# Graph attention on one core: natural row order, the normalise moved to VectorE, and another order of the last tile's mixing

### What is the reference?

```python
hw = hidden[None, :, :] * W[:, None, :]
e = jnp.einsum('knd,md->knm', hw, hidden) + b[:, None, None]
e = leaky_relu(e, 0.2)
alpha = jnp.where(adj == 1, e[0], -9e15)      # adj == 2, 3, 4 would take e[1..3]
alpha = softmax(alpha, axis=-1)
out = layernorm(x + alpha @ hidden)           # mean and variance over 128, eps 1e-5
```

### Which lines change?

Rows are taken in natural order: tile i holds rows 128i to 128i + 127, so a partition's pieces of x are single rows of 512 B, and the mask reads its integers without a step. GpSimd keeps the power (`deviation`); the subtraction and multiplication of each tile go to VectorE, in a slot 32 units behind the tile's first scores (two earlier for the tile before the last). In the last tile the two turned units are mixed after the fourth and the fifth of the six others, not after the sixth. The tail's slots are the same numbers, written otherwise.

```diff
-    x_rows = x_d.rearrange("(a p b) d -> p a b d", p=P, b=2)
-    adj_rows = adj_d.rearrange("(a p b) m -> b p a m", p=P, b=2)
-    out_rows = out_d.rearrange("(a p b) d -> b p a d", p=P, b=2)
+    x_rows = x_d.rearrange("(a b p) d -> p a b d", p=P, b=2)
+    adj_rows = adj_d.rearrange("(a b p) m -> b p a m", p=P, b=2)
+    out_rows = out_d.rearrange("(a b p) d -> b p a d", p=P, b=2)
...
-                nc.gpsimd.tensor_scalar(in_blocks(mask[:, s, cols]), in_rows(adj[:, s, cols]), -1.0, BIG,
+                nc.gpsimd.tensor_scalar(mask[:, s, cols], adj[:, s, cols], -1.0, BIG,
                                         ALU.add, ALU.mult).then_inc(mask_ready, 1)
...
-            def normalise(i, s):
+            def deviation(i, s):
                 pool.wait_ge(eps_added, i + 1)
                 nc.gpsimd.tensor_tensor(rstd[:, s:s + 1], var_eps[:, s:s + 1], minus_half[:, :],
                                         ALU.pow).then_inc(rstd_ready, 1)
-                pool.wait_ge(rstd_ready, i + 1)
-                if not first(i, 2):
-                    pool.wait_ge(stored[s], 8 * (i - s))
-                settled(pool)
-                nc.gpsimd.tensor_scalar(normed[:, s, :], y[:, s, :], mean_var[:, s, 0:1], rstd[:, s:s + 1],
-                                        ALU.subtract, ALU.mult).then_inc(norm_ready, 1)
...
                     mix_unit(i, g)
-                    if g == UNITS - 1:
+                    if g == UNITS - 1 and not is_last(i):
                         mix_turned(i, off % 2, 0)
+                    if is_last(i) and g == UNITS - 3:
+                        mix_turned(i, off % 2, 0)
+                    if is_last(i) and g == UNITS - 2:
+                        for n in range(1, TURNED):
+                            mix_turned(i, off % 2, n)
...
+        NORM_LAG = MIX_LAG + 17
...
+            def do_norm(j, r):
+
+                for i, slot in ((TILES - 2, -2), (2 * j + back(r, NORM_LAG)[0], 0)):
+                    off, u = back(r, NORM_LAG + slot)
+                    if u or 2 * j + off != i or not exists(i) or (slot == 0 and i == TILES - 2):
+                        continue
+                    s = i % 2
+                    dve.wait_ge(rstd_ready, i + 1)
+                    if not first(i, 2):
+                        dve.wait_ge(stored[s], 8 * (i - s))
+                    nc.vector.tensor_scalar(normed[:, s, :], y[:, s, :], mean_var[:, s, 0:1], rstd[:, s:s + 1],
+                                            ALU.subtract, ALU.mult).then_inc(norm_ready, 1)
...
                     do_tail(j, r, 4)
+                    do_norm(j, r)
                     do_masked(j, r)
```

More of the change, by code:

```diff
@@ L72, in ps @@
             return ctx.enter_context(nc.psum_tensor(name, shape, dt))
[L74 to L80, removed]
         def sem(name):
@@ L254, in wait_probT, with is_last @@
                 eng.wait_ge(mixed, UNITS * (k // UNITS_T) + k % UNITS_T + 1)
+        def is_last(tile):
+            return isinstance(tile, int) and tile == TILES - 1
         def exists(tile):
@@ L416, in pair @@
                         if c == 1 and exists(i - 3):
-                            normalise(i - 3, 1 - s)
+                            deviation(i - 3, 1 - s)
                         if exists(i + 1):
@@ L426, in _ @@
                 pair(j)
-            normalise(TILES - 1, 1)
+            deviation(TILES - 1, 1)
             pool.wait_ge(flag_ready, 1)
@@ L545, in mix @@
                     mix_unit(i, g)
-                    if g == UNITS - 1:
+                    if g == UNITS - 1 and not is_last(i):
                         mix_turned(i, off % 2, 0)
+                    if is_last(i) and g == UNITS - 3:
[3 more added lines that the diff above has]
+                            mix_turned(i, off % 2, n)
                 for n in range(1, TURNED):
                     off, u = back_t(j, r, MIX_LAG + UNITS + n - 1)
-                    if u == 0 and exists(2 * j + off):
-                        mix_turned(2 * j + off, off % 2, n)
+                    i = 2 * j + off
+                    if u == 0 and exists(i) and not is_last(i):
+                        mix_turned(i, off % 2, n)
             def mix_block(m, hi, lo, begin, end):
@@ L568, in mix_unit @@
                     last = mix_block(g * BLOCKS + k, probT_hi[:, n, P * k:P * k + P], probT_lo[:, n, P * k:P * k + P],
-                                     g == TURNED and k == 0, False)
+                                     g == TURNED and k == 0,
+                                     is_last(i) and g == UNITS - 1 and k == BLOCKS - 1)
                 last.then_inc(mixed, 1)
@@ L577, in mix_turned @@
                     last = mix_block(m, turned[:, s, m, :], turned[:, s, TURNED * BLOCKS + m, :],
-                                     False, m == TURNED * BLOCKS - 1)
+                                     False, not is_last(i) and m == TURNED * BLOCKS - 1)
                 last.then_inc(mixed, 1)
@@ L734, in exp_chunk @@
                 cols = slice(max(HALF * c, TURNED * BANK), HALF * c + HALF)
-                if cols.start == cols.stop:
+                if cols.start >= cols.stop:
                     return
@@ L966, in do_tail @@
             def do_tail(j, r, step):
-                off, u = back_0(j, r, MIX_LAG + (9, 9, 9, 10, 11, 11)[step])
+                off, u = back_0(j, r, MIX_LAG + TURNED + (7, 7, 7, 8, 9, 9)[step])
                 i = 2 * j + off
@@ L1105, in _ @@
                         tmp = [adj[:, 1, n * BANK:n * BANK + BANK].bitcast(f32) for n in range(3)]
-                        own(nc.vector.tensor_copy(in_blocks(a), in_rows(adj[:, 0, cols])))
+                        own(nc.vector.tensor_copy(a, adj[:, 0, cols]))
                         own(nc.vector.tensor_scalar(tmp[0], a, 1.0, NEG, ALU.is_lt, ALU.mult))
```

### Where does the old version spend its time?

How to read it: one execution, slowest core, us unless ns; L and a number is a source line. 1 busy time by engine, 2 the same in 40 slices (tenths; PEclk the granted TensorE clock), 3 DMA queues, 4 the chain that set the end, 5 groups by cost and what they waited for, 6 DMA issues and landing times.

```text
span 477.7 us, 11280 instructions
## 1 busy us (share of the span) xinstructions
PE 447.3 (94%) x3649; PEld 325.2 (68%) x3649; DVE 431.7 (90%) x859; ACT 419.9 (88%) x559; POOL 431.2 (90%) x295
## 2 busy tenths in 40 slices
PE   7869999999999999999999999999999999999974
PEld 6346767766776776776677677667777666777663
DVE  5989999999999999999999999999999999999983
ACT  5889899999898899999888999988898998889981
POOL 1759899999999999999999999999999999999932
PEclk9999999999999999999999999999999999999998
DMA  7973736666855565665567665565647566760140
GB/s 250 409 265 133 243 94 206 226 193 209 206 156 164 204 226 190 215 200 152 168 209 194 216 219 185 158 179 207 226 183 222 181 159 176 213 223 12 44 101 16
DMA packets 78903, 88.80 MB, mean 186 GB/s; under 512 B 68352, under 2 KB 74496, under 8 KB 74496
## 3 DMA queue, kind: packets, MB, share of 16 engines
q1 hardware_dynamic: 78176, 88.09, 58.7%
q10 hardware_dynamic: 672, 0.00, 0.1%
HBM read 69.21 MB, written 2.10 MB: 149 GB/s over the span
## 4 chain that ended last, share of the span: by engine, by line
DVE 35%; issue 28%; PE 27%; ACT 5%; DMA 2%; DVEq 1%; SPq 0%; POOL 0%; POOLq 0%; ACTq 0%
DVE probs L929 16%; PE work_ps L555 9%; DVE probT_lo L878 8%; PE work_ps L557 5%; PE score_ps L489 4%; PE work_ps L535 3%; PE score_ps L498 3%; PE score_ps L490 3%; DVE y_hi L978 2%; DMA x<-in_x 2%; DVE stats L991 2%; ACT probs L739 1%; DVE max_kink L958 1%; ACT probT_hi L769 1%; ACT relu L706 1%
## 5 line engine op out<-in xcount | busy, mean ns | idle before, releaser
L394 POOL TENSOR_TENSOR probs<-probs,relu 128x1024 f32<-128x1024 f32 x93 | 219.7, 2362 | 7.8 <-ACT relu L706 7.8
L388 POOL TENSOR_SCALAR mask<-adj 128x1024 bf16<-128x1024 int32 x128 | 173.3, 1364 | 12.5 <-DMA adj<-in_adj 12.5
L555 PE MATMUL work_ps<-xparts,probT_hi 128*128 128x257 f16 x768 | 149.8, 274 | 3.5 <-DVE probT_lo L878 1.6
L769 ACT ACTIVATE probT_hi<-work_ps 128x512 f16<-128x512 f32 x192 | 113.8, 593 | 39.7 <-PE work_ps L535 33.6
L706 ACT ACTIVATE relu<-probs,relu_bias 128x1024 f32<-128x1024 f32 x124 | 141.9, 1144 | 0.0
L557 PE MATMUL work_ps<-xparts,probT_lo 128*128 128x129 f16 x768 | 139.3, 218 | 0.0
L878 DVE SCALAR_TENSOR_TENSOR probT_lo<-work_ps,probT_hi 128x512 f16<-128x512 f32 x192 | 130.7, 681 | 2.7 <-ACT probT_hi L769 2.2
L535 PEld LDWEIGHTS work_ps<-ident,probs 128*128 128x128 f32 x768 | 95.0, 140 | 35.2 <-issue 0.3
L929 DVE CUSTOM_DVE_ANT_0 probs<-score_ps,mask,chunk_max 128x1024 f32<-128x1024 f32 x93 | 118.6, 1275 | 0.3 <-PE score_ps L498 0.3
L535 PE MATMUL work_ps<-ident,probs 128*128 128x128 f32 x768 | 114.9, 273 | 0.0
L739 ACT ACTIVATE probs<-probs,shift 128x1024 f32<-128x1024 f32 x96 | 110.0, 1146 | 0.0
(11 more groups left out here) (75 smaller groups left out, 371.2 us busy)
## 6 DMA issues: line engine op xcount, KB each, us to landing
adj<-in_adj SPq DMA_DIRECT2D x30, 2048.0 KB, 7.4
adj<-in_adj SPq DMA_DIRECT2D x4, 1024.0 KB, 12.9
x<-in_x SPq DMA_DIRECT2D x4, 512.0 KB, 8.5
out<-normed SPq DMA_DIRECT2D x32, 64.0 KB, 1.6
turned<-turn SPq DMA_TRANSPOSE x32, 3.7
w_col<-in_L_gnn_W ACTq DMA_DIRECT2D x1, 2.0 KB, 4.5
b_all<-in_L_gnn_b ACTq DMA_DIRECT2D x1, 2.0 KB, 6.6
```

The source lines that it names most:

```text
L388: nc.gpsimd.tensor_scalar(in_blocks(mask[:, s, cols]), in_rows(adj[:, s, cols]), -1.0, BIG, ALU.add, ALU.mult).then_inc(mask_ready, 1)
L394: nc.gpsimd.tensor_tensor(part, part, relu[:, c % 2, :], ALU.add).then_inc(leaky_ready, 1)
L555: nc.tensor.matmul(mixed_ps[:, 0:2 * D + 1], hi, xparts[:, m, 0:2 * D + 1], start=begin, stop=False, skip_group_check=True)
L769: nc.scalar.activation(out, trans_ps[:, bank(i, g), :], ACT.Copy, scale=PROB_SCALE).then_inc(high_ready, 1)
```

### What were the times without the change?

| what | value |
|---|---|
| median of the runs | 479.9 us |
| the profiled execution's own time | 479.63 us |
| its span | 477.7 us |
| TensorE (PE) busy | 447.3 us (94%) |
| VectorE (DVE) busy | 431.7 us (90%) |
| ScalarE (ACT) busy | 419.9 us (88%) |
| GpSimd (POOL) busy | 431.2 us (90%) |
| waits between 100 and 420 us: ScalarE for TensorE's transposes | 23.9 us |
| the same: VectorE's inv_sum for TensorE | 18.5 us (23 times) |
| the same: TensorE's weight loads for VectorE's low parts | 17.1 us (44 times) |
| the same: GpSimd's normalise for its own rstd | 6.8 us (23 times) |
| the same: any engine for GpSimd, but itself | none listed |
| one mask of 128x1024 on GpSimd (L388) | 1364 ns, mean of 128 |
| the last leaky add on VectorE (L942) | 1787 ns, mean of 31 |

### What did the forecast say?

The prediction took GpSimd to pace each tile, at a period of 13.90 us. From 479.9 us it took 9 for the tiles and 0.5 at the end and added 0.6, giving 471 us, range 463 to 481.

### Did it help?

Slower: a run takes 3.3% more time than it did.

The changed kernel takes 495.05 us in the median (494.25 to 498.24, 4 runs) beside 479.96 us before (479.61 to 480.07, 4 runs): a ratio of 1.0328, 95% interval 1.0282 to 1.0374. It is slower by 15.1 us, where 9 us less were forecast. The profiled run took 494.25 us with a span of 492.5 us, 14.8 us more than before.

A forecast was written before the change was run, and what follows sets the result against it.

The forecast's parts named there:

- The wait for GpSimd inside VectorE's add: VectorE's last leaky add in each tile: about 0.75 us of its 1.84 us is a wait for GpSimd's masks.
- GpSimd's amount of work set the pace: Each tile: GpSimd paces at 13.90 us; taking the normalise off it removes 0.80 + 0.24 = 1.04 us there.
- The failed step: VectorE in each tile: the added 128x128 normalise costs 0.2 to 0.3 us, scaled from the add, plus some lock waits.
- GpSimd's masks being done before the add: Each tile: GpSimd runs ahead, its masks finish before VectorE's last leaky add, and VectorE gains up to 0.75 us.
- forecast net gain of 0.32 us: Each of some 28 tiles: 0.32 us less after VectorE's new operation is paid, together -9 us.
- The cap on the gain: Each tile: TensorE, busy 94%, limits the gain to near 0.5 us.
- The end: End of the kernel: the last normalise costs 0.5 us less.
- The other mixing order in the last tile: Last tile: almost no gain, as TensorE's about 20 pairs of 0.17 us fill 467.50 to 471.10 in either order.
- The start: Start of the kernel: loading x in 512 B pieces costs perhaps 1 us, entered in the sum as +0.6.
- The forecast's rival: VectorE's normalise in SBUF waits for GpSimd's instruction, 0.5 us or more per tile; time 487 us; slower given 0.21.
- Its other half: Second part of the forecast's rival: VectorE's add still meets a GpSimd mask; no separate size or chance given.

### Why was the prediction wrong?

**The main cause: in 29 of 32 tiles VectorE's normalise waits for the GpSimd instruction at work, on the path, and the changed kernel takes 495.05 us in place of 479.96.** The normalise takes 0.767 us in the mean; moved to a later slot, in a pause of GpSimd, it takes 0.34 us and the kernel 473.99 us. Left in its slot but reading the mixing result in PSUM in place of y in SBUF (which leaves out the scaling by inv_sum and the adding of x in those rows), it takes 0.41 us, runs beside the mask, and the kernel takes 481.92 us. The normalise took 0.75 to 0.77 us in 28 tiles and 2.26 us in one, because GpSimd makes the deviation and goes straight into a mask of 1.05 us (or, once the masks are done, an add of 2.35 us), and VectorE comes to the normalise while that instruction runs. The Trainium skill, "SBUF — State Buffer", section "Who interferes with whom", says that a tensor_scalar can enter a two-port mode and then contends with GpSimd, and that the one issued first holds the shared ports for its whole instruction while the other is fully blocked; the trace agrees, 0.77 us ending 0.09 us behind the mask against 0.34 us alone.

**The wait for GpSimd inside VectorE's add was read rightly; that GpSimd's amount of work set the pace was not.** The forecast took GpSimd for the engine that sets the pace, because its only idle time in a tile was 0.24 us, and about 0.75 us of the last leaky add's 1.84 us for a hidden wait. With the normalise off GpSimd the mean add fell from 1787 to 1238 ns, and with the normalise in GpSimd's pause the tile's period fell from 13.96 to 13.65 us in the mean, 13.62 in an undisturbed tile. But GpSimd's busy time held a hidden wait too: its pair of masks took 3.22 us, 0.98 more than two masks of 1.12, so its own work in a period of 13.90 us was about 12.7 us. And with the normalise put back on GpSimd and its masks 0.3 us per tile shorter than before, GpSimd waited 0.7 us for ScalarE in a tile, and the period was still 13.97 us: it counts when GpSimd's masks run, not only how long.

**The failed step is the price of VectorE's new operation: "an estimate of 0.2 to 0.3 us", with lock waits only as "some".** The forecast counted on GpSimd's masks being done before the add, which came true, but for the normalise it did not look up what GpSimd would be running at that moment. The operation measured 0.76 us (0.34 alone) and moved the instruction behind it by about 0.67 us (307.07 to 307.74). So the forecast net gain of 0.32 us for each tile became a loss of 0.30 us: 27 periods of 14.26 in place of 13.96 us are 8.2 of the 14.8 us.

**The gain and the loss are on different loops.** Before, the tile's chain ran through VectorE's add. With the add shortened, the chain goes from ScalarE over VectorE's y, normalise and last masked quarter to TensorE and back, and VectorE waits 0.78 us for ScalarE behind the add. So of the add's 0.55 us at most 0.34 us became gain (13.96 to 13.62 us), while of the normalise's 0.67 us 0.64 counted (13.62 to 14.26 us). The cap on the gain was put near 0.5 us and with TensorE; it was 0.34 us. That the loop of ScalarE, VectorE and TensorE sets it is read from the chain of the changed kernel, 14.26 less 0.67 us, and was not tested by itself.

**The end was to gain 0.5 us and lost 3.9.** The normalise of one of the last tiles took 2.26 us behind a leaky add. TensorE, waiting for VectorE, was busy 0.69 us of 3, and in the 3 us after that its granted clock was 0.60; that tile took 14.25 us in place of 10.79. With the source in PSUM there was no such stall (0.41 us), and the tile still took 12.40 us, at a granted clock of 0.61 in a stretch of 3 us: so 1.85 of the 3.46 us went with the stall, and the other 1.61 came with the lower clock, which the stall alone does not explain. The other mixing order in the last tile was forecast to give almost nothing. In the three kernels with it and without that stall the last period was 8.74, 8.68 and 9.13 us, against 8.99 before: no run shows a gain or loss from it by itself. The last normalise did end earlier, 2.8 us after the last inv_sum in place of 3.5, but from the issue of the last store to the end it took 3.8 us in place of 3.0; why stays open.

**The start cost 2.3 us; the forecast named perhaps 1 us and put 0.6 in its sum.** A 512 KB piece of x lands 9.9 us after its issue, in the median, where it took 8.5 us with rows in pairs, and all later work moves: the second piece reached ScalarE at 10.01 us, 8.39 before. That is 1.6 us; the other 0.7 us are the first tile's last leaky add, which met a mask and took 1.96 us in place of 1.23.

**The forecast's rival named the mechanism.** It put the time at 487 us if the loss came; "VectorE's normalise ... itself waits for the GpSimd instruction at work, 0.5 us or more" came true, with 0.42 us of wait in a usual tile (0.76 less 0.34). Its other half, that the add still meets a mask, did not hold in the changed kernel past the first tile. It held with the normalise put back on GpSimd: add 1.9 us, period 13.97 us, 481.48 us.

### What carries over to other kernels?

When an operation moves from GpSimd to VectorE, look at what GpSimd runs in the very slot that it moves to, and price the operation with the rest of that instruction, not alone: here the same 128x128 operation took 0.34, 0.77 or 2.26 us by that. Such a wait appears in no list of waits, only as an instruction that is longer than its like and ends just behind GpSimd's; put the operation in a pause of GpSimd, or, where the value that it needs lies in PSUM, let it read that. A gain on one loop between the engines counts only as far as the next loop allows, a loss on that next loop counts almost in full.

### What did the runs show that was not expected?

A kernel can settle into one of two phases: with the normalise back on GpSimd, tiles took 13.62 us from 111 to 152 us and 13.97 us later, with the add at 1.28 and 1.94 us, by whether it came before or after the second mask began. GpSimd's mask of 128x1024 took 1.04 us on neighbouring integers and 1.12 us on every second one. And near the end TensorE's granted clock fell to half for a few us, with a VectorE stall of 2.26 us before it and, with the source in PSUM, without one; there the tile took 1.61 us longer than before.
